# Six chunks' leaves of the table in layer 0's heads: made by VectorE in place of ScalarE

**Profile.** One profiled execution on the slowest core, in us unless ns is written; L12 is line 12 of the kernel. 1 busy time (PEld: TensorE's weight loads), 2 busy tenths in 40 slices (PEclk: granted clock), 3 DMA queues, 4 the chain that ended last, 5 costly groups with the idle time before them and its releaser, 6 DMA issues. The chain is left out here.

```text
span 409.5 us, 5602 instructions; the slowest of 8 cores (398.9 to 409.5 us)
## 1 busy us (share of the span) xinstructions
PE 324.8 (79%) x1727; PEld 236.7 (58%) x1727; DVE 209.8 (51%) x477; ACT 241.1 (59%) x620; POOL 115.0 (28%) x108
## 2 busy tenths in 40 slices
PE   4674856897697799897977878876699999879993
PEld 4553544575475567786867757543455555645451
DVE  1538666568566722459999944346433333411111
ACT  3475457776878555786867555747666666752100
POOL 1024441632643522264633100202342222100000
PEclk9887787988988999999999996968999999999999
DMA  5630123105000022285516044000000000000001
GB/s 152 201 129 3 46 71 118 47 19 160 10 0 5 1 85 85 70 281 169 149 48 214 2 124 135 0 0 0 2 1 2 0 2 0 2 0 2 0 0 43
DMA packets 12690, 24.36 MB, mean 59 GB/s; under 512 B 2272, under 2 KB 6768, under 8 KB 12656
## 3 DMA queue, kind: packets, MB, share of 16 engines
q1 hardware_dynamic: 12656, 23.96, 18.8%
HBM read 23.55 MB, written 0.41 MB: 58 GB/s over the span
## 5 line engine op out<-in xcount | busy, mean ns | idle before, releaser
L930 ACT ACTIVATE first_hd_probs<-first_hd_s_ps,first_hd_negmax 128x128 f32<-128x128 f32 (+2 forms) x96 | 45.0, 470 | 37.3 <-DVE first_hd_negmax L1003 36.9
L329 ACT ACTIVATE first_all_lut_leaf<-first_all_lut_bits,first_all_lut_table,first_all_lut_steps 128x268 f32<-128x268 uint8 x112 | 58.7, 598 | 0.0
L1003 DVE TENSOR_REDUCE first_hd_negmax<-first_hd_s_ps 128x1 f32<-128x128 f32 (+2 forms) x96 | 37.3, 418 | 39.0 <-PE first_hd_s_ps L832 38.0
L840 PE MATMUL first_hd_t_ps<-first_all_identity,first_hd_probs 128*128 128x128 f32 x192 | 36.0, 285 | 24.4 <-ACT first_hd_probsT L937 17.5
L840 PEld LDWEIGHTS first_hd_t_ps<-first_all_identity,first_hd_probs 128*128 128x128 f32 x192 | 21.8, 142 | 40.3 <-issue 28.0
L1066 POOL TENSOR_TENSOR first_hd_RS<-first_hd_RS,first_at0i_sin 128x384 f32<-128x384 f32 x16 | 16.7, 1044 | 80.2 <-DVE first_hd_RS L998 80.1
L937 ACT ACTIVATE first_hd_probsT<-first_hd_t_ps 128x128 f32<-128x128 f32 (+2 forms) x48 | 17.3, 388 | 19.3 <-PE first_hd_t_ps L840 19.2
L937 ACT ACTIVATE first_probsT<-first_hd_t_ps 128x128 f32<-128x128 f32 (+2 forms) x48 | 17.0, 385 | 14.8 <-PE first_hd_t_ps L840 14.8
L1066 POOL TENSOR_TENSOR first_hd_RS<-first_hd_RS,first_loaded_ahead 128x384 f32<-128x384 f32 x8 | 8.0, 996 | 61.2 <-DVE first_hd_RS L998 61.2
L997 DVE TENSOR_TENSOR first_all_gate<-first_hd_fold_ps,first_at0i_cos 128x384 f32<-128x384 f32 x16 | 8.8, 552 | 27.6 <-PE first_hd_fold_ps L78 27.6
L831 PE MATMUL first_hd_s_ps<-first_at0i_KE,first_hd_QE 128*128 128x128 f32 (+2 forms) x48 | 18.1, 485 | 5.8 <-POOL first_at0i_KO L1071 4.5
(11 more groups left out here) (250 smaller groups left out, 849.3 us busy)
## 6 DMA issues: line engine op xcount, KB each, us to landing
first_weights_to_fold<-in_fold SPq DMA_DIRECT2D x8, 640.0 KB, 4.2
first_at0i_stage_fold<-in_fold SPq DMA_DIRECT2D x8, 448.0 KB, 3.9
first_all_lut_index<-in_index SPq DMA_DIRECT2D x4, 536.0 KB, 4.6
first_at_moe_raw_up<-in_w_up SPq DMA_DIRECT2D x8, 256.0 KB, 3.6
first_at_moe_raw_gate<-in_w_gate SPq DMA_DIRECT2D x8, 256.0 KB, 3.5
first_at_moe_raw_down<-in_w_down SPq DMA_DIRECT2D x8, 256.0 KB, 2.7
first_at0i_stage_plain<-in_plain SPq DMA_DIRECT2D x8, 192.0 KB, 3.8
first_plain<-in_plain SPq DMA_DIRECT2D x1, 1024.0 KB, 7.9
```

What stands on the lines that cost most here:

```text
L329: nc.scalar.activation(out, lut_bits(g, 0, chunk), ACT.Identity, bias=g["table"][:, 2 * i:2 * i + 1], scale=g["steps"][:, i:i + 1]).then_i ...
L840: mm = nc.tensor.transpose(t_ps[n % 2][:, j * P:(j + 1) * P], PR[:, h % BACK, starts[i] + j, :], ident[:])
L930: nc.scalar.activation(PR[:, h % BACK, starts[i]:starts[i + 1], :], score(h, i).rearrange("p (j n) -> p j n", j=SEES[i]), ACT.Exp, bias=NM ...
L1003: nc.vector.tensor_reduce(NM[:, h % BACK, i:i + 1], score(h, i), AX.X, ALU.max, negate=True).then_inc(s.max_done, 1)
```

**Timings so far.**

| | before |
|---|---|
| median of 3 runs | 414.48 us |
| profiled execution, its own time | 411.69 us |
| its span (slowest core, 7, an odd one) | 409.5 us |
| spans of the odd cores | 406.4 to 409.5 us |
| spans of the even cores | 398.9 to 402.1 us |
| TensorE busy | 324.8 us (79%) |
| VectorE busy | 209.8 us (51%) |
| ScalarE busy | 241.1 us (59%) |
| GpSimd busy | 115.0 us (28%) |
| leaves on ScalarE, all stages (L329) | 128 of 128x268, about 0.60 us each |

**Computes.**

```python
def _ghost_linear(x, idx, lut):
    w = lut[idx]                       # lut: 16 floats, idx: 688x256 or 256x688 int32
    return jnp.einsum('bsh,oh->bso', x, w)
...
gate = _ghost_linear(x, gate_idx, lut)
up = _ghost_linear(x, up_idx, lut)
h = jax.nn.silu(gate) * up
return _ghost_linear(h, down_idx, lut)
```

**Modification.** The four leaves at the end of heads 0 to 11 of layer 0 are no longer made by ScalarE but by VectorE, with a `tensor_scalar` (multiply, then add) of the same input and output. They come last in the head's VectorE work, behind `lut_select_first` in even heads, and have a semaphore of their own. Each of the other ten chunks is made as before.

```diff
+def lut_own_leaves(nc, g, lut, chunk, which):
+
+    for i in which:
+        out = g["leaf"][:, chunk % 2, i, :] if i else g["LW"][:, lut_columns(chunk)]
+        nc.vector.tensor_scalar(out, lut_bits(g, 0, chunk), g["steps"][:, i:i + 1], g["table"][:, 2 * i:2 * i + 1],
+                                ALU.mult, ALU.add).then_inc(lut.own_leaves, 1)
+
+
 def lut_select_first(nc, dve, g, lut, chunk):
 
     leaf, made = g["leaf"][:, chunk % 2], g["LW"][:, lut_columns(chunk)]
-    dve.wait_ge(lut.leaves_done, LUT_HALF * (chunk + 1))
+    if chunk in LUT_HEADS0:
+        dve.wait_ge(lut.own_leaves, LUT_HALF * (LUT_HEADS0.index(chunk) + 1))
+    else:
+        dve.wait_ge(lut.leaves_done, LUT_HALF * (chunk + 1 - (len(LUT_HEADS0) if chunk >= LUT_HEADS0.stop else 0)))
...
                 for i in range(EARLY, TILES):
                     exps(h, i)
-                if p in chunk_of:
-                    lut_leaves(nc, act, g, lut, chunk_of[p], (LEFT, RIGHT)[e])
                 if h == 3 and layer == 0:
                     router.scalar(nc, act)
...
                 if e == 0 and p - 1 in chunk_of:
                     lut_select_first(nc, dve, g, lut, chunk_of[p - 1])
+                if p in chunk_of:
+                    if h == 0:
+                        dve.wait_ge(lut.steps_done, 1)
+                        dve.wait_ge(lut.bits_done, 5)
+                    lut_own_leaves(nc, g, lut, chunk_of[p], (LEFT, RIGHT)[e])
```

More of the change, by code:

```diff
@@ L176, in build @@
         }
-        lut = top.named("table_loaded index_loaded0 index_loaded1 steps_done bits_done leaves_done level_done made")
+        lut = top.named("table_loaded index_loaded0 index_loaded1 steps_done bits_done leaves_done own_leaves level_done made")
         g.update(shared_memory(nc, w, top))
```

**After the run.**

| | before | after |
|---|---|---|
| median of 4 runs | 413.76 us (411.22 to 415.82) | 423.91 us (422.38 to 425.83) |
| profiled execution, span of the slowest core | 409.5 us (core 7) | 420.7 us (core 3) |
| odd cores | 406.4 to 409.5 us | 419.0 to 420.7 us |
| even cores | 398.9 to 402.1 us | 412.0 to 417.6 us |

A forecast was written before the change was run, and what follows sets the result against it. TensorE was taken to set the pace under layer 0's heads, idling mainly for turned probabilities. On the slowest, odd core, +6.0 us at even ends and -1.2 us at odd ends gave +4.8 us: 419.3 us, 8 in 10 between 411.5 and 424.5.

The forecast's parts named there:

- main term: Even-head ends of layer 0, pairs 1 to 5: VectorE's added leaves delay the next maxima, +6.0 us.
- In an even head VectorE, not ScalarE, is last: End of even heads: exponentials wait 0.46 us for VectorE's maxima, so ScalarE's leaves cost nothing there.
- 1.2 us lie on the chain in full, in pairs 1 to 5, +6.0 us: Even-head ends: four VectorE leaves, estimated at 1.2 us, delay maxima, exponentials, turned copies and TensorE in full; +6.0 us.
- In pair 0 there is nothing yet to turn, so I count nothing: End of head 0: with no probabilities to turn yet, the leaves on VectorE were counted as costing nothing.
- At the odd ends ScalarE gains 0.9 us, six times, but TensorE is mostly busy; -1.2 us: Odd-head ends: 2.1 us of ScalarE leaves become 1.2 us on VectorE; 5.4 us at most, counted as -1.2 us.
- the rival that the odd ends set the pace and 5.4 us come off: Odd-head ends set the pace, VectorE's added time hides in TensorE's queue: 409.1 us; faster by over 1% had 0.16.
- Even cores: Whole kernel: even cores, shorter by some 8 us, should stay below the slowest core, an odd one.

**Why the prediction came out as it did.**

The forecast was 419.3 us, 4.8 us more than before, since VectorE's new leaves would land on a chain. The kernel took 423.9 us against 413.8, a ratio of 1.0279 (1.0239 to 1.0319). The direction held, and so did the mechanism of the main term, but that term, 6.0 us, measured 10.2 us. Two smaller terms failed too: the end of head 0 was counted as nothing and cost about 1 us, and a gain of 1.2 us that was set against the loss didn't show.

**Main cause of the slowdown, shown.** At the end of each even head of layer 0, VectorE makes predicated copies and only then the row maxima of the next head. ScalarE's exponentials, its copies of the turned probabilities and then TensorE wait for those maxima. Four leaves were put between the copies and the maxima. TensorE's wait for the turned probabilities rose from 16.7 to 17.5 us on the four odd cores to 26.5 to 26.9 us. With only the even heads' leaves on VectorE the kernel took 423.2 us (ratio 1.0260), with only the odd heads' 414.9 us (1.0064). With all 48 leaves on VectorE, but those 24 placed behind the first two maxima, it took 414.4 us (1.0042), against the 423.9 us of the change. So it was the place of half of the leaves, not the amount of work given to VectorE.

**"In an even head VectorE, not ScalarE, is last": right.** In pair 3 ScalarE sat idle for 0.46 us ahead of the exponentials although it had made its own leaves, so they cost nothing. Two runs bear it out: they differ only in whether ScalarE makes the even heads' leaves or VectorE makes them behind the next two maxima, and they took 414.9 and 414.4 us (ratios 1.0064 and 1.0042, with intervals that overlap).

**"1.2 us lie on the chain in full, in pairs 1 to 5, +6.0 us": the step that failed, by its size.** On core 7 VectorE's time from the large copy to the maxima grew by 1.33, 1.98, 2.48, 2.46 and 1.99 us in these pairs, together 10.24 us. In pair 1 GpSimd wasn't at work beside VectorE, in the others it was. Three things are in it. The leaves at their free rate are dearer than the integer instructions they were priced by: four take 1.33 us (2.60 less 1.27 in pair 1) and not 1.05 to 1.2. In the other four pairs the first leaf took 1.08 us and not 0.41, as GpSimd's addition for the keys was under way. And in two pairs the large copy took 1.67 us and not 1.19, as it began with 0.76 us of GpSimd's multiplication still ahead, and not 0.26. With GpSimd's additions held back until the leaves were made, the first leaf took 0.38 us and the second copy 0.43 us, and the kernel 418.5 us (1.0164). About two fifths of the loss went away in that run. It also shortened the second copy, which was long in the kernel before as well (1.24 us), so not all of it is the change's own collision; the added part is 0.67 us in four pairs and 0.48 us in two, some 3.6 us.

**"In pair 0 there is nothing yet to turn, so I count nothing": wrong.** The maxima of head 1 and its exponentials wait all the same. With the leaves of head 0 ahead of them, ScalarE idled 4.29 us there on core 7 where it had idled 0.63, and from head 0's first exponentials to head 1's the odd cores took 9.7 us in the mean and not 8.7. With only the even heads' leaves on VectorE it was 9.3 to 10.3 us. In the kernels without leaves at this place it was 7.4 to 9.0 us. Part of it is GpSimd again: with the leaves there but its additions held back it was 8.3 to 9.2 us.

The warning about GpSimd stood in the profile of before. A 268-element predicated copy took 1.24 us at this place and 0.45 us a few microseconds later, and GpSimd's addition took 1.56 us in the mean for one half of the keys against 1.06 us for the other. I had quoted the 1.24 us for its end and hadn't asked why it was long. The Trainium skill has a rule for it in "SBUF — State Buffer", section "Who interferes with whom": VectorE and GpSimd share a pair of ports as an exclusive lock; a VectorE instruction in a 2-port mode, which `tensor_scalar` can enter, or one with two SBUF inputs, beside a GpSimd instruction that reads SBUF, waits for the GpSimd instruction under way, and the other way round. The trace agrees in its times: the first leaf at 98.53 us lasted until 99.61, just past the end of GpSimd's addition at 99.45. By the same section of the Trainium skill `tensor_reduce` never contends on trn2, and the trace agrees: two maxima took 0.61 us beside GpSimd's addition (at 98.03 us, in the run with the leaves placed later) and 0.61 us without it (at 100.52 us, in the change).

**"At the odd ends ScalarE gains 0.9 us, six times, but TensorE is mostly busy; -1.2 us": right in part, the gain not found.** With leaves moved at the odd ends alone, the exponentials of the even head started 0.73 to 0.93 us earlier against the head before at four of the six ends. At the other two, pairs 0 and 2, VectorE also has the router's work, became the last, and they started 0.56 and 0.72 us later. The stretch from head 3 to head 13 took 75.1 to 75.2 us against 73.2 to 74.4. The kernel became 0.64% slower, not faster. So the rival that the odd ends set the pace and 5.4 us come off falls too. My expectation ahead of that experiment, 4 us gained, was worse than the prediction.

**Even cores: right.** They grew as well, but the slowest of them (417.6 us) stayed below the odd ones (419.0 to 420.7 us).

**What stays open.** VectorE's longer path to the maxima in pairs 1 to 5 grew by 10.25 us, against 10.2 us between the medians and 11.5 us by the ratio. In the experiments a rest remains too: 2.6 us measured against 0.5 us more on that path with the odd heads' leaves alone, 1.7 against 0.7 with the left-hand leaves placed later, 10.7 against 9.2 with the even heads' alone. Most of it lies in the places that this path leaves out. The odd ends of pairs 0 and 2, 1.3 us together, were later in the first two of these runs and not in the third; the end of head 0 was later by 1.1 us in the third. That gives 1.8, 2.0 and 10.3 us. For the change the same sum gives 12.5 us, 1.0 more than the ratio says; with GpSimd held back it gives 5.7 against 6.8 us. That each of these delays passes on in full is argued, not shown. TensorE's granted clock is a candidate for the differences left. The rows of core 7 from 100 to 160 us give its mean as PEclk, the third column from the right; first of the kernel before:

```profile
100.00:160.00 60.00, 50.69 (x321) 36.55 (x320) 31.28 (x78) 39.99 (x119) 23.16 (x21) 0.91 0.11 36
```

The same of the change:

```profile
100.00:160.00 60.00, 43.90 (x264) 32.32 (x265) 42.06 (x106) 28.23 (x93) 22.72 (x20) 0.83 0.10 31
```

These windows don't hold the same matmuls, and the clock of the stretch also differs between the cores of one run (0.91 to 0.97 before, on the four odd cores), so they can't price it. One short stretch can. With the odd heads' leaves alone, from head 0's first exponentials to head 1's, the same 24 matmuls ran on core 3 at the full 2.4 GHz and on core 1 at a mean share of 0.58, part of the time at the lower level of 1.2 GHz:

```profile
40.35:47.76 7.41, 4.66 (x24) 3.06 (x24) 5.33 (x18) 4.55 (x12) 5.95 (x6) 1.00 0.15 40
```

```profile
39.07:48.04 8.97, 7.56 (x24) 5.09 (x24) 5.60 (x18) 4.55 (x13) 6.01 (x6) 0.58 0.00 1
```

So 1.6 us went with the lower clock there, more than the differences left. On the twelve odd cores of the three kernels without leaves at this place it is the same: five took 7.4 to 7.7 us at a mean share of 0.96 to 1.00, seven took 9.0 us at 0.58 to 0.76. No run held the clock fixed, and how much of them comes from it isn't settled.

**What to carry to other kernels.**

Before work moves to another engine, ask what stands behind it in that engine's order: here 1.3 us of leaves in front of the maxima of each odd head cost 10 us in all, and the same leaves behind two maxima and a reciprocal left the kernel some 2 us slower. Take the price of the moved instruction from the place where it will stand; if a neighbour of the same shape takes 1.24 us there and 0.46 us elsewhere, the new one can be long as well, as the first leaf was (1.08 us). Ask it at each place by itself: the odd ends looked alike, but at two of them VectorE had the router's work and became the last. And here ScalarE, relieved of work that TensorE wasn't waiting for, gave nothing back.

**What the runs showed of the hardware.**

VectorE and GpSimd took turns where I had expected them to run side by side. In the traces a predicated copy of 804 elements took 1.05 us with GpSimd idle, 1.18 when GpSimd's multiplication had 0.26 us to go and 1.67 when it had 0.76; one of 268 elements took 0.44 or 1.24 us; a leaf 0.41 or 1.08 us; GpSimd's addition of 64x384 took 1.0 us, but 1.66 when VectorE's large copy was under way. With GpSimd held back both of VectorE's short instructions were short in every pair that makes leaves. The leaf itself, uint8 in and float32 out, took 0.41 us on VectorE against 0.60 us on ScalarE; when four followed each other, they started 0.33 us apart on VectorE and about 0.5 us apart on ScalarE.

The summary rows of leaf 0 (minimum, median and longest in ns; then first and last start), of the change, core 7:

```profile
L337 DVE TENSOR_SCALAR first_all_lut_weights<-first_all_lut_bits,first_all_lut_steps,first_all_lut_table x6: 414/1082/1085, 46.3 to 132.4; 128x268 f32<-128x268 uint8 x6
```

And with GpSimd's additions held back:

```profile
L337 DVE TENSOR_SCALAR first_all_lut_weights<-first_all_lut_bits,first_all_lut_steps,first_all_lut_table x6: 382/403/419, 44.0 to 125.9; 128x268 f32<-128x268 uint8 x6
```
